# Decay attention: scores kept in two bank pairs, copied out by ScalarE, and weighed two steps later

## The edit

The scores of step K+1 are made first in TensorE's step K, so one step ahead. ScalarE copies them out of the bank pair into an SBUF buffer (`d_sc`, three of them), and VectorE weighs from that copy in step K (for K-2) ahead of its scan, where it had weighed K-1 behind the scan. The exponential of the second softmax moves from an own instruction on `d_p` into the copy out of `d_T`. The four filling matmuls are left out. GpSimd does the placing of K-1 at the head of step K, where it stood at the tail of step K-1, and its second subtraction after the indirect DMA. `qT`, `kT` and `decay` have three buffers in place of two. The order of the work of groups on TensorE and ScalarE moves too, and VectorE makes `d_y` from the transposed sums at the end of an odd step, behind the scan, where it stood ahead of the scan in the even step that follows. The diff, cut to its core (comment lines name the engine):

```diff
# GpSimd, in step K
...
                     if step_there(K - 1):
+                        u, d, h = (K - 1) % 2, (K - 1) % KEEP_D, 2 * ((K - 1) % PAIRS)
+                        pool.wait_ge(U["scanned"], K)
+                        if K - 1 >= KEEP_D:
+                            pool.wait_ge(U["weighed"], K - KEEP_D)
+                        pool.tensor_tensor(decay[d][:], later[u][:, 0:2 * SEG].rearrange("p (e s) -> p e s", e=2),
+                                           posg[:, h:h + 2, :], ALU.mult).then_inc(U["placed"], 1)
                         pool.wait_ge(U["inv_total"], 2 * K)
                         pool.wait_ge(U["placed"], K)
...
-                    if step_there(K):
-                        u = K % 2
-                        h = 2 * j
-                        pool.wait_ge(U["scanned"], K + 1)
-                        if K >= 2:
-                            pool.wait_ge(U["weighed"], K - 1)
-                        pool.tensor_tensor(decay[u][:], later[u][:, 0:2 * SEG].rearrange("p (e s) -> p e s", e=2),
-                                           posg[:, h:h + 2, :], ALU.mult).then_inc(U["placed"], 1)
# TensorE
...
                 def turn(K, e):
                     w = 2 * K + e
-                    pe.wait_ge(U["exped2"], K + 1)
+                    pe.wait_ge(U["shifted2"], K + 1)
...
-                    if step_there(K):
-                        scores(K)
-                        if quad_there((K - 6) // 2):
-                            pe.wait_ge(Q["attT_kept"], (K - 6) // 2 + 1)
-                        for _ in range(WARM):
-                            nc.tensor.matmul(bO[:], ident_b[:], fill[:], start=True, stop=True)
+                    if step_there(K + 1):
+                        if (K + 1) % PAIRS == 0:
+                            pe.wait_ge(G["q_kept"], 2 * ((K + 1) // PAIRS + 1))
+                            pe.wait_ge(G["k_kept"], (K + 1) // PAIRS + 1)
+                        if K >= 1:
+                            pe.wait_ge(U["shifted"], 2 * K)
+                            pe.wait_ge(U["copied"], K)
+                        scores(K + 1, bS[(K + 1) % 2]).then_inc(U["scored"], 1)
+                    if K % 2 and quad_there(i):
+                        values(i)
                     if step_there(K - 3):
                         turn(K - 3, 0)
...
# ScalarE
...
-                    nc.scalar.activation(pT[w % KEEP_T][:], bT[:, 0:SEG], ACT.Copy).then_inc(U["pT_kept"], 1)
+                    nc.scalar.activation(pT[w % KEEP_T][:], bT[:, 0:SEG], ACT.Exp).then_inc(U["pT_kept"], 1)
...
-                    if step_there(K - 2):
-                        w = (K - 2) % KEEP_P
-                        act.wait_ge(U["shifted2"], K - 1)
-                        nc.scalar.activation(p2[w][:], p2[w][:], ACT.Exp).then_inc(U["exped2"], 1)
...
+                    if step_there(K):
+                        act.wait_ge(U["shifted"], 2 * (K + 1))
+                        nc.scalar.activation(ex[K % 2][:], ex[K % 2][:], ACT.Exp).then_inc(U["exped"], 1)
+                    if step_there(K - 3):
+                        keep_turned(K - 3, 1)
+                    if step_there(K):
+                        if K >= KEEP_S:
+                            act.wait_ge(U["weighed"], K - KEEP_S + 1)
+                        nc.scalar.activation(sc[K % KEEP_S][:], bS[K % 2][:, :, 0:SEG], ACT.Copy).then_inc(U["copied"], 1)
+                    if step_there(K - 1):
+                        u = (K - 1) % KEEP_D
+                        act.wait_ge(U["scaled"], K)
+                        nc.scalar.activation(decay[u][:], decay[u][:], ACT.Ln, bias=1e-18).then_inc(U["log_done"], 1)
...
# VectorE, after the max and the subtraction of K and ahead of the scan of K
...
+                    if step_there(K - 2):
+                        u, w, d = K % 2, (K - 2) % KEEP_P, (K - 2) % KEEP_D
+                        dve.wait_ge(U["copied"], K - 1)
+                        dve.wait_ge(U["decay_made"], K - 1)
+                        if K - 2 >= KEEP_P:
+                            dve.wait_ge(U["turned"], 2 * (K - 1 - KEEP_P))
+                        nc.vector.scalar_tensor_tensor(p2[w][:], decay[d][:], 1e-5, sc[(K - 2) % KEEP_S][:],
+                                                       ALU.max, ALU.mult).then_inc(U["weighed"], 1)
...
-                    if step_there(K - 1):
-                        u, w = (K - 1) % 2, (K - 1) % KEEP_P
-                        dve.wait_ge(U["decay_made"], K)
...
-                        nc.vector.scalar_tensor_tensor(p2[w][:], decay[u][:], 1e-5, bS[u][:, :, 0:SEG],
-                                                       ALU.max, ALU.mult).then_inc(U["weighed"], 1)
```

More of the change, by code:

```diff
@@ L1304, in phase_decay_attention @@
     KEEP_V, KEEP_P, KEEP_T, KEEP_M = 3, 3, 8, 2
-    WARM = 4
+    KEEP_Q, KEEP_D, KEEP_S = 3, 3, 3
     with ExitStack() as ctx:
@@ L1321, in phase_decay_attention @@
         hide_f, hide = m_.sb("d_hide_f", [P, SEG]), m_.sb("d_hide", [P, SEG], BF16)
-        ident_b, fill = m_.sb("d_ident_b", [P, P], BF16), m_.sb("d_fill", [P, 512], BF16)
+        ident_b = m_.sb("d_ident_b", [P, P], BF16)
         notfirst, half = m_.sb("d_notfirst", [P, 1]), m_.sb("d_half", [P, 2])
@@ L1331, in phase_decay_attention @@
         hT, hTr = m_.sb("d_hT", [P, 2 * P]), m_.sb("d_hTr", [P, SEG])
-        qT = [m_.sb(f"d_qT{u}", [P, 2, 4 * P]) for u in range(2)]
-        kT = [m_.sb(f"d_kT{u}", [P, 2, 2 * P]) for u in range(2)]
+        qT = [m_.sb(f"d_qT{u}", [P, 2, 4 * P]) for u in range(KEEP_Q)]
+        kT = [m_.sb(f"d_kT{u}", [P, 2, 2 * P]) for u in range(KEEP_Q)]
         v = [m_.sb(f"d_v{u}", [P, 6, NH, STRIP]) for u in range(KEEP_V)]
@@ L1336, in phase_decay_attention @@
         rtot = [m_.sb(f"d_rtot{u}", [P, 2, 2, 2]) for u in range(2)]
-        ex, decay = [[m_.sb(f"d_{name}{u}", [P, 2, SEG]) for u in range(2)] for name in ("ex", "decay")]
+        ex = [m_.sb(f"d_ex{u}", [P, 2, SEG]) for u in range(2)]
+        decay = [m_.sb(f"d_decay{u}", [P, 2, SEG]) for u in range(KEEP_D)]
         later = [m_.sb(f"d_later{u}", [P, 1 + 2 * SEG]) for u in range(2)]
         p2 = [m_.sb(f"d_p2{u}", [P, 2, SEG]) for u in range(KEEP_P)]
+        sc = [m_.sb(f"d_sc{u}", [P, 2, SEG]) for u in range(KEEP_S)]
         pT = [m_.sb(f"d_pT{u}", [P, SEG]) for u in range(KEEP_T)]
@@ L1351, in phase_decay_attention @@
         U = {name: m_.sem(f"d_{name}") for name in
-             ("scored", "max_made", "shifted", "exped", "scanned", "inv_total", "placed", "scaled", "log_done",
-              "root_done", "decay_made", "weighed", "max2_made", "shifted2", "exped2", "turned", "pT_kept")}
+             ("scored", "copied", "max_made", "shifted", "exped", "scanned", "inv_total", "placed", "scaled", "log_done",
+              "root_done", "decay_made", "weighed", "max2_made", "shifted2", "turned", "pT_kept")}
         Q = {name: m_.sem(f"dq_{name}") for name in ("near_done", "attended", "attT_kept", "back", "inv_sum", "y_made")}
@@ L1362, in phase_decay_attention @@
         LOADS = 18
-        READY = 15
+        READY = 14
         FIRST, LAST = -24, NQ + 8
@@ L1425, in _ @@
                             .then_inc(fetched[n % KEEP_M], 16)
+                    if step_there(K - 2):
+                        u, w = (K - 2) % 2, (K - 2) % KEEP_P
+                        pool.wait_ge(U["max2_made"], 2 * (K - 1))
+                        pool.tensor_tensor(long(p2[w]), long(p2[w]), wide(mx2[u], 1, P), ALU.subtract)
+                        pool.tensor_tensor(short(p2[w]), short(p2[w]), wide(mx2[u], 0, HALF), ALU.subtract)\
+                            .then_inc(U["shifted2"], 1)
                     n = m + 5
@@ L1482, in _, with scores @@
                 pe.wait_ge(ready, READY)
-                def scores(K):
+                def scores(K, bank):
                     m, j = K // PAIRS, K % PAIRS
[L1486 to L1491, removed]
+                    s, c = m % KEEP_Q, j // 2
                     for e in range(2):
-                        nc.tensor.matmul(bS[u][:, e, 0:SEG], ident_b[:], hide[:], start=True, stop=False)
+                        nc.tensor.matmul(bank[:, e, 0:SEG], ident_b[:], hide[:], start=True, stop=False)
                     for g, S in ((0, 1), (1, 1), (0, 0), (1, 0)):
@@ L1498, in scores @@
                             r = slice(STRIP * (j % 2 * 2 + e), STRIP * (j % 2 * 2 + e) + 2 * HD)
-                            last = nc.tensor.matmul(bS[u][:, e, cols],
+                            last = nc.tensor.matmul(bank[:, e, cols],
                                                     qT[s][r, c, (2 * g + S) * P:(2 * g + S + 1) * P],
                                                     kT[s][r, c, keys], start=False, stop=(g == 1 and S == 0))
-                    last.then_inc(U["scored"], 1)
+                    return last
                 def turn(K, e):
                     w = 2 * K + e
-                    pe.wait_ge(U["exped2"], K + 1)
+                    pe.wait_ge(U["shifted2"], K + 1)
```

(122 more changed lines are left out.)

10 lines of the change are left out of this document (2 added, 8 removed).

## The program it belongs to

```python
q, k, v = (proj(q_w, q_b), proj(k_w, k_b), proj(v_w, v_b))
scores = einsum('bhqd,bhkd->bhqk', q, k) / sqrt(dk)
p_ = softmax(where(mask, scores, -1e32)) * mask          # mask: lower triangle
distcum, disttotal = cumsum(p_, -1), p_.sum(-1, keepdims=True)
pos = abs(idx[:, None] - idx[None, :])
dist = sqrt(clip((disttotal - distcum) * pos, 0))
total_effect = clip(exp(dist * -softplus(gammas)), 1e-5, 1e5)
p = softmax(where(mask, scores * total_effect, -1e32))
p[:, :, 0, :] = 0
out = einsum('bhqk,bhkd->bhqd', p, v)
```

## Where the time went without the edit

| | |
|---|---|
| median of 3 runs | 2861.0 us (2846.41 to 2875.91) |
| profiled execution, its own time | 2857.05 us |
| its span | 2855.0 us |
| busy over the span: PE, DVE, POOL, ACT | 77%, 58%, 55%, 48% |
| mean granted TensorE clock | 0.77 |

### One profiled run, no edit

The page is one execution under the profiler, slowest core; times in us unless marked ns, Lnnn a source line. Parts: engine busy times, 40 slices in busy tenths (PEclk is TensorE's granted clock), DMA queues, the critical chain, the costliest instruction groups (busy, mean ns, idle before and its releaser), DMA issues. The chain is left out here.

```text
span 2855.0 us, 51907 instructions
## 1 busy us (share of the span) xinstructions
PE 2188.2 (77%) x18588; PEld 1560.4 (55%) x18588; DVE 1660.3 (58%) x3445; ACT 1367.6 (48%) x2802; POOL 1579.8 (55%) x1921
## 2 busy tenths in 40 slices
PE   6999499999400099993598888888888888888385
PEld 5888367777300055551365555656656555665274
DVE  4898367777560044444366667666666666667424
ACT  1443156666300044441356666666566666656332
POOL 6563034444137734441777777686676876655271
PEclk9998589999655599996667777676676776666587
DMA  1110220000001255551000000000000000000002
GB/s 45 39 40 20 94 85 2 2 2 2 2 21 52 78 141 148 145 148 49 11 4 5 4 4 5 4 5 4 5 4 5 4 5 4 1 1 1 4 1 60
DMA packets 97275, 89.85 MB, mean 31 GB/s; under 512 B 55373, under 2 KB 82893, under 8 KB 97040
## 3 DMA queue, kind: packets, MB, share of 16 engines
q0 software_dynamic: 21616, 49.41, 6.0%
q1 hardware_dynamic: 75424, 37.32, 5.0%
HBM read 55.90 MB, written 30.79 MB: 30 GB/s over the span
## 5 line engine op out<-in xcount | busy, mean ns | idle before, releaser
L1471 POOL TENSOR_TENSOR d_decay<-d_later,d_posg 128x768 f32<-128x768 f32 x128 | 232.3, 1815 | 321.3 <-DVE d_later L1870 321.3
L1512 PE MATMUL d_T<-ident,d_p 128*128 128x128 f32 x768 | 170.2, 344 | 171.6 <-ACT d_pT L1646 100.7
L1870 DVE TENSOR_TENSOR_SCAN d_later<-d_cont,d_ex 128x768 f32<-128x768 f32 x128 | 230.9, 1804 | 76.6 <-ACT d_ex L1664 76.6
L1512 PEld LDWEIGHTS d_T<-ident,d_p 128*128 128x128 f32 x768 | 112.5, 174 | 244.5 <-issue 232.8
L1831 DVE TENSOR_REDUCE d_mx<-d_S 128x4 f32<-128x512 f32 x128 | 88.5, 692 | 252.5 <-PE d_S L1499 252.5
L1282 DVE TENSOR_TENSOR e_cont<-e_h,e_upto 128x512 f32<-128x512 f32 x91 | 62.9, 691 | 282.6 <-ACT e_upto L1181 282.6
L1499 PEld LDWEIGHTS d_S<-d_kT,d_qT 16*128 16x128 f32 x2048 | 172.4, 249 | 65.0 <-issue 65.0
L1499 PE MATMUL d_S<-d_kT,d_qT 16*128 16x128 f32 (+1 forms) x2048 | 192.7, 343 | 0.0
L1105 PE MATMUL e_X<-ident,e_xt 128*128 128x128 f32 x182 | 40.1, 302 | 197.9 <-DMA e_xt<-sent_rows 197.9
L1659 ACT ACTIVATE d_decay<-d_decay 128x768 f32<-128x768 f32 x128 | 107.3, 838 | 154.0 <-POOL d_decay L1411 154.0
L1068 POOL DMA_INDIRECT sent_rows<-moe_rows,slot x128 | 125.1, 977 | 101.2 <-DVE slot L1258 62.5
(11 more groups left out here) (375 smaller groups left out, 6267.5 us busy)
## 6 DMA issues: line engine op xcount, KB each, us to landing
sent_rows<-b_blank SPq DMA_DIRECT2D x14, 845.0 KB, 11.1
e_xt<-sent_rows SPq DMA_DIRECT2D x91, 130.0 KB, 2.6
back_rows<-e_ys SPq DMA_DIRECT2D x91, 64.0 KB, 1.6
out_h<-g_Y SPq DMA_DIRECT2D x8, 512.0 KB, 4.0
rows<-in_table,idx POOLq DMA_INDIRECT x128
sent_rows<-moe_rows,slot POOLq DMA_INDIRECT x128, 2.3
d_moe<-back_rows,slot POOLq DMA_INDIRECT x128, 2.5
e_wt<-in_pair_w,e_pair POOLq DMA_INDIRECT x91
```

Of the source, the lines that this page charges most:

```text
L1471: pool.tensor_tensor(decay[u][:], later[u][:, 0:2 * SEG].rearrange("p (e s) -> p e s", e=2), posg[:, h:h + 2, :], ALU.mult).then_inc(U["pl ...
L1512: last = nc.tensor.transpose(bT[:, t * P:(t + 1) * P], p2[K % KEEP_P][:, e, t * P:(t + 1) * P], ident[:])
L1870: nc.vector.tensor_tensor_scan(later[u][:, 1:1 + 2 * SEG], cont[:], ex[u][:].rearrange("p e s -> p (e s)"), 0.0, ALU.mult, ALU.add)\
```

## Measured

The edit saved 3.5% of the run time.

The changed kernel took 2757.07 us (median of 4 runs, 2744.16 to 2779.35) against 2858.94 us before: ratio 0.9648, interval 0.9562 to 0.9735. That is 102 us less where 215 were forecast, and 7 us above the range. The profiled execution took 2779.35 us; its span is 2777.6 us, at a mean clock of 0.778. A ratio and its interval are taken from the fast runs alone, against runs of the kernel before made in the same round (medians 2859, 2846 and 2843 us), so a ratio further down need not match the median beside it.

The account below looks back on a forecast made before the run. Before, a loop through scores, weighing and scan bound the step; after, TensorE, nearly level with GpSimd: 7.11 us plus waits, 8.2 a step. 128 steps times 1.68 us is 215 us less: 2646 us, between 2560 and 2750.

Parts of the forecast that it names:

- VectorE stays at 6.55 us a step and GpSimd keeps its 7.16: Busy time per step of the stage: VectorE's 6.55 us and GpSimd's 7.16 us were forecast to stay as before.
- The two waits of 2.5 us a step: VectorE's max waiting for scores (1.95 us a step) and scan waiting for its exponential (0.57), forecast to nearly go.
- The scores wait for the weighing, and that sets the step: Loop named for the kernel before, 9.88 us a step: scores await the previous pair's weighing, which stands behind VectorE's scan.
- The cut: Forecast effect on that loop: ScalarE's copy frees the bank early, scores run a step ahead, waits of 2.5 us nearly go.
- The clock is the doubt; useful work will hold it: TensorE's clock, 0.70 before: useful work nearly replaces the filling; if 0.50, about 2940 us (slower by over 1%: chance 0.06).
- The two rows given for the clock: Profile readings behind the clock forecast: 1.00 after a full stretch of TensorE, 0.50 after thinner ones.
- TensorE without the filling 7.11 us, ScalarE's new copy about 0.97: Forecast work per step: TensorE 7.11 us at mean clock 0.70; ScalarE's copy of 768 elements, twice 0.485, about 0.97 us.
- TensorE's added waits of 0.6 to 1.1 us: TensorE's two transposes per step wait for ScalarE's copy between them: 0.6 to 1.1 us added, giving 8.2 us a step.
- GpSimd's floor: Least step time forecast from GpSimd: its 7.16 us of work with small gaps, 7.5 us a step.

## Afterwards

### Why the prediction was wrong in size and right in direction

The change made the kernel faster, 2757 us against 2859 (ratio 0.965), but by 102 us where 215 were forecast. **The main cause is that VectorE and GpSimd now hold each other up.** In the new order VectorE's two large instructions, the scan and the weighing, both read two inputs from SBUF and run beside GpSimd's. With both reading one input from PSUM the kernel took 2577 us (ratio 0.907); with the scan alone so 2644 (0.933), and with the weighing alone so 2709 (0.951, whose interval overlaps that of the change a little). Sizes and numbers of the instructions stayed in these runs, what they read and so computed did not. The profiled stage, from the first scan to the last, took 1239.8 us before, 1136.9 in the changed kernel and 961.4 with both inputs moved; the last two differ by 175 us, close to the 180 between the medians. So the mutual waits took 175 of the 278 us by which the stage could be shorter. Where the gain itself came from is read from the waits: TensorE makes the next scores first in its step, and the max's wait for scores, 1.95 us a step before, is gone. No run takes that part of the change alone.

Point by point:

- *VectorE stays at 6.55 us a step and GpSimd keeps its 7.16.* This step failed. They came out at 8.22 and 8.85 us. The forecast carried the old durations over, though the change moved the scores of the weighing from PSUM to SBUF, and put the weighing, the scan and GpSimd's placing, scaling, subtraction and indirect DMA side by side. Two signs stood in the trace of the kernel before. The scan had two SBUF inputs there too, and a small GpSimd instruction that began beside it took 2.16 us, where the shortest of its kind took 0.73:

```profile
1753.20 1.90 DVE L1870 TENSOR_TENSOR_SCAN d_later<-d_cont,d_ex 128x768 f32<-128x768 f32 x1 [0.99 <-ACT d_ex L1664]
```
```profile
1753.46 2.16 POOL L1451 TENSOR_TENSOR H<-H,d_cb 128x256 f32<-128x256 f32 x1
```

The placing and the weighing also ran together, but the weighing read one input from PSUM, and neither took longer for it (at most 1.85 and 0.95 us in all 128 steps):

```profile
2003.15 1.81 POOL L1471 TENSOR_TENSOR d_decay<-d_later,d_posg 128x768 f32<-128x768 f32 x1 [2.98 <-DVE d_later L1870]
...
2003.27 0.92 DVE L1884 SCALAR_TENSOR_TENSOR d_p<-d_decay,d_S 128x768 f32<-128x768 f32 x1
```

With that one input moved to SBUF in the kernel before, the weighing went from 0.93 to 2.30 us.
- *The two waits of 2.5 us a step nearly go.* Right: the max waits no more for scores, and the scan's wait for its exponential is 0.18 us (13.7 over 76).
- *The scores wait for the weighing, and that sets the step.* Wrong as a reading of the kernel before. In 800 us TensorE waited 10 us for the weighing, but 109 us for the copy `d_pT` and for `d_y`, both of which stand behind work on the scores that TensorE had made at the head of the same step. Making the weighing 1.37 us longer cost 1.6% (47 us) of a possible 175. The cut worked all the same, which was luck as far as this reading goes: scores a step ahead shorten the other loop too.
- *The clock is the doubt; useful work will hold it.* It held, 0.71 in the stage against 0.70 before, though TensorE was busy for 77% of it and not for 86% as before. With the filling put back the clock rose to 0.84 and the time stayed, 2783 against 2757 us with overlapping intervals. In the kernel before, on the other hand, leaving the filling out cost 2.3%, at a clock of 0.63 in the stage and TensorE busy for 75%. Why 77% went with 0.71 and 75% with 0.63 is open. The two rows given for the clock show less than the forecast drew from them: the clock was 1.00 in 2 us with TensorE busy for 0.83 and 0.50 in 2 us with 1.76; and in the same trace TensorE was busy for 3.99 us from 2012 to 2016 at a clock of 0.53 and then 0.50.
- *TensorE without the filling 7.11 us, ScalarE's new copy about 0.97.* 7.06 (536.89 over 76) and 0.81 us: right, and a little high.
- *TensorE's added waits of 0.6 to 1.1 us, and so 8.2 us a step, nearly level with GpSimd at 7.5.* The changed kernel took 9.21 us a step in the stretch read, and TensorE waited 1.78 us (135.1 over 76) for its transposes alone, of which 1.51 for GpSimd. Without the mutual waits the step was 7.55 us: TensorE was busy for 6.70 us (532.63 over 79.5) at a clock of 0.76, and idle for 0.85, within the 0.6 to 1.1 allowed. What was too high is the 7.11. That 7.55 lies close to the 7.5 named as GpSimd's floor is luck: GpSimd was busy for only 6.74 us (536.21 over 79.5), partly because only 63 of the steps of that stretch had an indirect DMA. This error, 8.2 for 7.55, hid part of the other one.

"SBUF — State Buffer" of the Trainium skill, section "Who interferes with whom", says that a VectorE instruction with two SBUF inputs contends with a GpSimd instruction that reads SBUF. By that rule, the trace agrees: with two SBUF inputs the weighing took from 0.94 to 4.46 us, and with one of them in PSUM, the scan's likewise, from 0.94 to 0.96 in all 128 steps. Section "SBUF: two separate sides" of the same page of the Trainium skill says that whoever starts first holds the shared pair for the whole instruction. The waiting for a whole instruction is in the trace, as the scan of 3.48 us went on for 1.62 us after a placing had ended; who started first is not borne out by the profile's starts, as that scan began 0.06 us ahead of the placing, which took 1.80 us all the same.

### What to carry to other kernels

When a change moves an input of a VectorE instruction from PSUM to SBUF, or lets VectorE instructions with two SBUF inputs run beside GpSimd, do not carry the durations of before over: where the two engines' large instructions overlap, let one wait the other out in the sum. Look for it afterwards by the shortest and the median of one line. Here an unchanged shortest with a longer median was waiting inside the instruction, which no list of waits shows. And ask of an engine that seems idle or busy what it waits for in its own order, before naming the loop: the idle time of the consumer (here the max, 158 us) tells who is late, not why.

### What was not expected of the hardware

The issue of an indirect DMA by GpSimd is held up too: 0.99 us in the kernel before and with both inputs moved, 1.68 in the changed kernel, at most 2.58. One of them, and the scan beside it:

```profile
2011.50 2.12 DVE L1863 TENSOR_TENSOR_SCAN d_later<-d_cont,d_ex 128x768 f32<-128x768 f32 x1
```
```profile
2012.16 2.24 POOL L1424 DMA_INDIRECT d_moe<-back_rows,slot  x1 [0.16 <-issue]
```

With the scan's input alone moved to PSUM the mean was 1.02. "SBUF — State Buffer" of the Trainium skill, section "Who interferes with whom", reports a probe in which `tensor_tensor` did not stall a DMA, and infers as the reason that `tensor_tensor` takes only the read side of the shared pair and descriptor generation needs the write side. Here a scan with two SBUF inputs did hold an indirect DMA up, and for this form the measurement decides. This DMA takes its row numbers from `slot` in SBUF; whether that read or the writing of descriptors was held up, no run here shows.

And the mutual waiting costs GpSimd nothing that the profile calls idle: it was "busy" for 96% of the stage, 8.85 us a step, with work that had taken 7.16 us a step before.
